# Graph layer on one core: z stores issued by ScalarE instead of SyncE, and 20 instead of 15 gathers fetched row by row

**Profiler page.** How to read it: one execution, slowest core, us unless ns; L and a number is a source line. 1 busy time by engine, 2 the same in 40 slices (tenths; PEclk the granted TensorE clock), 3 DMA queues, 4 the chain that set the end, 5 groups by cost and what they waited for, 6 DMA issues and landing times.

```text
span 2300.8 us, 55994 instructions
## 1 busy us (share of the span) xinstructions
PE 2137.6 (93%) x14141; PEld 1563.3 (68%) x14141; DVE 1923.2 (84%) x3707; ACT 1260.7 (55%) x1934; POOL 1595.6 (69%) x1647
## 2 busy tenths in 40 slices
PE   5799999999999999999999999999996799999996
PEld 4567666767666676667666666667664688888883
DVE  6779888988888888889888888889875688888886
ACT  5556555555555555556555555555542455555554
POOL 5777777777777777777777777777777455555543
PEclk9999999999999999999999999999997799999997
DMA  7555555655555565555555555555554677777741
GB/s 206 167 175 180 183 182 169 188 169 182 187 183 175 176 188 169 182 178 182 179 182 183 173 181 187 170 182 186 174 171 149 241 251 251 256 244 254 246 160 56
DMA packets 180264, 431.13 MB, mean 187 GB/s; under 512 B 38666, under 2 KB 67978, under 8 KB 180023
## 3 DMA queue, kind: packets, MB, share of 16 engines
q1 hardware_dynamic: 132664, 336.44, 43.0%
q0 software_dynamic: 44512, 91.15, 15.2%
q10 hardware_dynamic: 2848, 0.92, 0.2%
HBM read 318.71 MB, written 109.66 MB: 186 GB/s over the span
## 4 chain that ended last, share of the span: by engine, by line
POOL 56%; PE 21%; issue 19%; DMA 2%; DVE 1%; ACT 1%; DVEq 0%; POOLq 0%; SPq 0%; ACTq 0%
POOL edge_buf L698 56%; PE ps L934 8%; PE ps L923 8%; PE ps L944 2%; DMA edge_buf<-p_table,src_idx 2%; PE ps L998 1%; PE ps L999 0%; DVE edge_buf L1210 0%; PE ps L871 0%; ACT edge_buf L1195 0%; DMA w_all<-in_L_gnn_w 0%; ACT edge_buf L1197 0%; PE ps L887 0%; PE ps L886 0%; PE ps L851 0%
## 5 line engine op out<-in xcount | busy, mean ns | idle before, releaser
L698 POOL DMA_INDIRECT edge_buf<-p_table,src_idx x1391 | 1322.4, 951 | 434.2 <-issue 418.8
L1065 ACT ACTIVATE edge_buf<-ps,vecs 128x512 f32<-128x512 f32 x391 | 268.8, 688 | 721.4 <-PE ps L871 678.8
L1281 DVE TENSOR_SCALAR node_hot_a<-ps,node_id 128x512 fp32r<-128x512 f32 x571 | 406.4, 744 | 54.1 <-PE ps L887 52.8
L1281 DVE TENSOR_SCALAR node_hot_c<-ps,node_id 128x512 fp32r<-128x512 f32 x566 | 402.8, 744 | 49.8 <-PE ps L887 46.1
L851 PE MATMUL ps<-edge_buf,wT 128*128 128x512 f32 x708 | 396.1, 642 | 2.8 <-ACT edge_buf L1065 2.7
L871 PEld LDWEIGHTS ps<-ident,edge_buf 128*128 128x128 f32 x1401 | 171.1, 144 | 312.6 <-DMA edge_buf<-p_table,src_idx 186.9
L733 POOL TENSOR_SCALAR edge_buf<-edge_buf,bn_k 128x1024 f32<-128x1024 f32 x196 | 234.1, 1195 | 206.9 <-PE ps L923 193.6
L1147 ACT ACTIVATE edge_buf<-ps,minus_one 128x1024 f32<-128x1024 f32 x196 | 217.9, 1112 | 190.9 <-PE ps L923 190.9
L871 PE MATMUL ps<-ident,edge_buf 128*128 128x128 f32 x1401 | 221.4, 281 | 94.0 <-DMA edge_buf<-p_table,src_idx 93.4
L1281 DVE TENSOR_SCALAR node_hot_b<-ps,node_id 128x512 fp32r<-128x512 f32 x380 | 273.8, 744 | 37.9 <-PE ps L887 37.9
L1269 DVE BATCH_NORM_STATS2 stats<-edge_buf 128x6 f32<-128x512 f32 x384 | 262.6, 684 | 26.7 <-ACT edge_buf L1065 26.7
(11 more groups left out here) (125 smaller groups left out, 2937.5 us busy)
## 6 DMA issues: line engine op xcount, KB each, us to landing
edge_buf<-in_edge_attr SPq DMA_DIRECT2D x130, 768.0 KB
z_edges<-edge_buf SPq DMA_DIRECT2D x130, 768.0 KB
edge_buf<-z_edges SPq DMA_DIRECT2D x130, 768.0 KB, 4.3
win_rows<-p_table SPq DMA_DIRECT2D x1920, 0.5 KB
edge_buf<-p_table,src_idx POOLq DMA_INDIRECT x1391
edge_buf<-p_table ACTq DMA_DIRECT2D x1280, 0.5 KB
w_all<-in_src SPq DMA_DIRECT2D x37, 256.0 KB
p_table<-x_sb SPq DMA_DIRECT2D x7, 448.0 KB, 2.7
```

Source lines behind the costliest of these rows:

```text
L698: pool.indirect_dma_start(out=g_buf[0:rows, r % U, k * C:(k + 1) * C], out_offset=None, in_=p_dram[:, :], in_offset=bass.IndirectOffsetOnA ...
L1065: act.activation(z_buf[:, n % EB, 0:edges], bank[:, 0:edges], ACT.Identity, bias=vecs[:, 5:6]).then_inc(saved, 1)
L1281: dve.tensor_scalar(node_hot[order % RING], src_bank[j % 2], node_id[:, a:a + 1], None, ALU.is_equal).then_inc(node_hot_dve, 1)
```

**Timings so far.**

| | us |
|---|---|
| time, median of 3 | 2305.76 (2304.03 to 2305.95) |
| profiled execution, its own time | 2302.57 |
| span of the profile | 2300.8 |
| TensorE busy | 2137.6 (93%) |
| VectorE busy | 1923.2 (84%) |
| GpSimd busy | 1595.6 (69%) |
| ScalarE busy | 1260.7 (55%) |
| mean granted TensorE clock | 0.976 |

**Task.**

```python
h = relu(layernorm(x))                                  # 6250 x 128
h = concat([h[src], edge_attr], axis=1) @ w1.T + b1     # 200000 edges x 128, called z below
h = elu(batchnorm(h))
agg = segment_sum(h, dst) / max(count(dst), 1)          # dst is sorted
out = concat([relu(layernorm(x)), agg], axis=1) @ w2.T + b2
return x + elu(batchnorm(out))
```

**Modification.** The store of a z chunk is now issued by ScalarE, in the first step of the next chunk, right behind the copy of transposed edges of that step; the tail's store stands behind ScalarE's loop. SyncE has no z stores any more. A row-fetched gather is spread over six chunks instead of eight (21 or 22 rows per chunk instead of 16), which makes 20 such gathers instead of 15; the register loads of a chunk's node numbers are made at once, ahead of its first half. ScalarE's own row fetches stay.

```diff
@@ -121,8 +121,8 @@
         return [(j * NT + a, j, a) for j, g in enumerate(PICKED) for a in range(NT)
                 if g - (GAP - 1) + a * GAP // NT == step]
 
-    ROW_CHUNKS = 8
-    ROW_BATCH = P // (2 * ROW_CHUNKS)
+    ROW_CHUNKS = 6
+    ROW_FIRST = [P * part // ROW_CHUNKS for part in range(ROW_CHUNKS + 1)]
     ROW_K = K - 1
     BY_ROWS = [next(n for n in range((f + 1) * ROW_CHUNKS * H + 8, GROUPS) if n not in PICKED)
                for f in range(FULL // H // ROW_CHUNKS - 1)]
@@ -472,16 +472,6 @@
                 wait(sp, e_turned, c * H - EB + H)
                 sp.dma_start(e_buf[:, half * H:(half + 1) * H, :], e_full[:, c * H:(c + 1) * H, :]).then_inc(e_in[half], 16)
 
-            def z_complete(n):
-
-                wait(sp, q_saved, regular_to(n))
-                wait(sp, picked_saved, picked_to(n))
-
-            def store_z(c):
-                half = c % 2
-                z_complete(c * H + H)
-                sp.dma_start(z_dram[c, :, :], z_buf[:, half * H:(half + 1) * H, :].rearrange("p a b -> p (a b)")).then_inc(z_out[half], 16)
-
             def load_bases():
 
                 sp.wait_ge(base_ready, 1)
@@ -503,23 +493,26 @@
                 sp.dma_start(row_idx[:, f % 2, :], row_src[BY_ROWS[f]:BY_ROWS[f] + 1, ROW_K, :],
                              allow_slow_non_contiguous=True).then_inc(row_idx_in[f % 2], 16)
 
+            row_nodes = {}
+
             def fetch_rows(c, half):
 
                 f, part = divmod(c - 2, ROW_CHUNKS)
                 if not 0 <= f < len(BY_ROWS):
                     return
-                first = (part * 2 + half) * ROW_BATCH
-                if first == 0:
-                    sp.wait_ge(p_out, 16 * LTURNS)
-                    sp.wait_ge(row_idx_in[f % 2], 16 * (f // 2 + 1))
-                    if f >= 2:
-                        sp.wait_ge(q_ready, BY_ROWS[f - 2] + 1)
-                _, nodes = nc.values_load_multi_w_load_instructions(
-                    row_idx[0:1, f % 2, first:first + ROW_BATCH], engines=(mybir.EngineType.SP,), min_val=0, max_val=N - 1,
-                    skip_runtime_bounds_check_because="node numbers are below N")
-                for i, node in enumerate(nodes):
-                    p = first + i
-                    sp.dma_start(win_rows[p:p + 1, f % 2, :], p_dram[ds(node, 1), :]).then_inc(rows_in[f % 2], 16)
+                first, end = ROW_FIRST[part:part + 2]
+                middle = (first + end) // 2
+                if half == 0:
+                    if part == 0:
+                        sp.wait_ge(p_out, 16 * LTURNS)
+                        sp.wait_ge(row_idx_in[f % 2], 16 * (f // 2 + 1))
+                        if f >= 2:
+                            sp.wait_ge(q_ready, BY_ROWS[f - 2] + 1)
+                    _, row_nodes[c] = nc.values_load_multi_w_load_instructions(
+                        row_idx[0:1, f % 2, first:end], engines=(mybir.EngineType.SP,), min_val=0, max_val=N - 1,
+                        skip_runtime_bounds_check_because="node numbers are below N")
+                for p in range(first, middle) if half == 0 else range(middle, end):
+                    sp.dma_start(win_rows[p:p + 1, f % 2, :], p_dram[ds(row_nodes[c][p - first], 1), :]).then_inc(rows_in[f % 2], 16)
                 if part == ROW_CHUNKS - 1 and half == 1 and f + 2 < len(BY_ROWS):
                     load_row_indices(f + 2)
 
@@ -549,18 +542,9 @@
                     if BY_ACT[f - 2] // H + 2 == c:
                         sp.wait_ge(q_ready, BY_ACT[f - 2] + 1)
                         load_act_indices(f)
-                if c >= 2:
-                    store_z(c - 2)
                 fetch_rows(c, 1)
             sp.wait_ge(e_turned, FULL - H)
             sp.dma_start(e_buf[0:TAIL_ROWS, 0, :], e_tail).then_inc(e_in[0], 16)
-            store_z(CHUNKS - 2)
-
-            def store_rest():
-                store_z(CHUNKS - 1)
-                z_complete(GROUPS)
-                sp.dma_start(z_dram[CHUNKS, :, 0:TAIL_E], z_buf[:, 0, 0:TAIL_E]).then_inc(z_out[0], 16)
-
 
             def all_z_stored():
                 sp.wait_ge(z_out[0], 16 * (CHUNKS // 2 + 1))
@@ -572,7 +556,6 @@
                     for landed in z_out:
                         sp.wait_ge(landed, 16 * U)
                 if isinstance(it, int) and it == 0 and c == 2:
-                    store_rest()
                     all_z_stored()
                     sp.wait_ge(z_counted, GROUPS)
                 wait(sp, lin_ready, (it - 1) * PU + -(-(c * H + H) // 2))
@@ -1119,11 +1101,28 @@
                     p = first + i
                     act.dma_start(act_rows[p:p + 1, f % 2, :], p_dram[ds(act_nodes[f, batch][i], 1), :]).then_inc(act_rows_in[f % 2], 16)
 
+            def z_complete(n):
+
+                wait(act, q_saved, regular_to(n))
+                wait(act, picked_saved, picked_to(n))
+
+            def store_z(c):
+                half = c % 2
+                z_complete(c * H + H)
+                act.dma_start(z_dram[c, :, :], z_buf[:, half * H:(half + 1) * H, :].rearrange("p a b -> p (a b)")).then_inc(z_out[half], 16)
+
+            def store_tail():
+
+                z_complete(GROUPS)
+                act.dma_start(z_dram[CHUNKS, :, 0:TAIL_E], z_buf[:, 0, 0:TAIL_E]).then_inc(z_out[0], 16)
+
             act.wait_ge(vec_in, 16 * 6)
             keep_eT(0)
             for n in range(GROUPS):
                 if n + 1 < GROUPS:
                     keep_eT(n + 1)
+                if n > 0 and n % H == 0:
+                    store_z(n // H - 1)
                 for block_next in blocks_of(n + 1):
                     match_nodes(*block_next)
                 fetch_rows(n, 0)
@@ -1136,6 +1135,7 @@
                         spread_sources(j)
                     if n == g - GAP - 1:
                         spread_sources_16(j)
+            store_tail()
 
 
             def exponent(it, q, groups, rows):
```

**Estimate beforehand.** The prediction took GpSimd's stream of gathers to bound the edge stage. Five gathers fewer at 1.26 us each save 6.3 us, so 2305.8 - 6.3 = 2299.5 us, with a range of 2295.5 to 2304.0.

**After the run.** The kernel now needs 5.4% more time.

The change made the kernel slower: 2431.91 us (2426.76 to 2436.03) against 2305.86 us, a ratio of 1.0541 with a 95% interval of 1.0525 to 1.0556. The profiled execution took 2426.76 us, its span 2424.9 us. ScalarE's last eviction of z ended 1911.9 us after the start of the span instead of 1790.3, so 121.6 of the 124.1 us that the span grew by lie in the edge stage.

What follows compares the result with a forecast made beforehand.

Steps and rivals of the forecast that it cites:

- SyncE's time per chunk: SyncE in the edge stage: rows, register loads and edge load cost about 11.3 us, against 13.5 us a chunk lasts.
- the register load: SyncE's register load of node numbers: 0.12 us per number, read from a load of eight.
- A second term: SyncE's row DMAs in the edge stage: 0.39 us a row, for 21.3 rows per chunk.
- GpSimd was the bound: Edge stage: GpSimd's stream of gathers binds the kernel; the chain runs through its line for 56% of the span.
- TensorE had room: Edge stage: TensorE waited 60.1 us for gathered rows, so a gather stream shorter by much less is passed on.
- The change of queue was harmless: Stores on ScalarE: one issue, about 0.4 us per chunk, with 45% of its time idle; z traffic unchanged.
- the 6.3 forecast: Five gathers off GpSimd at 1.26 us each take 6.3 us off the path setting the edge stage's end.
- The way to a loss that the prediction named: Edge stage: TensorE held up 0.6 us per chunk and pacing, 13 us added, about 2312 us; chance of slower 0.10.

**Why the prediction was wrong.**

The prediction was that GpSimd's gathers set the pace of the edge stage, that five gathers fewer save 5 x 1.26 = 6.3 us, and that SyncE could take over their rows, since 11.3 us of work per chunk (three groups of 512 edges) fit into 13.5 us. It gave 2299.5 us; the kernel took 2431.91.

**The step that failed was SyncE's time per chunk.** In the trace after the change two edge loads of SyncE lie 14.58 us apart in the mean, against 13.29 before, over the 120 chunks in which it fetches rows. It waited for TensorE only 2.4 us in 1600: it had become the pacemaker. Its last row went out 155.6 us later than before (1808.5 against 1652.9); some of that was made up in the last chunks, which have no rows, and the edge stage ended 121.6 us later. The edge load of each chunk went out late, TensorE waited 146.1 us for edges, where no such wait had shown before, and GpSimd, with less to do, waited 118.9 us for TensorE.

**The mis-sized term was the register load.** The estimate took 0.12 us per node number from a load of eight, so 2.5 us for 21.3; the loads took 512.4 / 120 = 4.27 us in the mean. The price of a number is not one figure. A load of 21 numbers from a 32-byte step took 1.60 us, one of 21 from off such a step 4.47 us (0.21 us a number), and up to 7.56 us where a z store was issued beside it. What the loads took above 1.60 or 1.62, 4.47 (21 numbers) and 4.67 us (22) adds up to about 82 of the 512.4 us, an estimate of the stores' part. The old halves of eight rows all began on such steps, so the trace held no load off a step to read the price from; the new cut, 128 divided by 6, put four of six starts off them. The Trainium skill, "Runtime: NRT & Kernel Launch", section "Instruction fetch mechanics", gives about 200 ns per register for a register load even in bulk, for loads that by the same page come from HBM. Here the numbers come from on-chip memory: the 0.21 us per number off the step are close to that figure, while eight numbers in 0.72 us and 24 in 1.61 us are not, and there the measurement decides.

**That slow register loads are the main cause is shown by two runs.** With the cut points alone moved to 0, 24, 40, 64, 88, 104 and 128, everything else as changed, the register loads took 179.6 instead of 512.4 us in sum, SyncE had 201.2 us to spare, and the kernel took 2299.6 us, 0.26% (0.16 to 0.35%) below the kernel before. With all six starts put off the 32-byte steps, at the same counts, it took 2499.2 us in one run, and the loads of 21 numbers that had taken 1.6 us took 4.5. Only 7 of its 120 loads had a z store beside them, against 47 in the kernel as changed, so the loss does not need a store beside the load.

**A second term was too small but did not decide.** Rows issued one behind the other lay 0.45 us apart in the mean, not 0.39 (the batch that was read was a quick one: inside the batches of the kernel before the mean was already 0.43), so 21.3 rows cost 9.6 us instead of 8.3. With the register load of 4.27 us and the edge load of 0.41 that makes 14.3 of the 14.58 us. With loads of 1.50 us in the mean (179.6 / 120) and the 0.41 us edge load that makes 11.5 us, inside the 13.24 us between edge loads of the run with moved cut points, which paid the same for its rows.

**The other steps held.** GpSimd was the bound and TensorE had room: once SyncE kept pace, GpSimd stood in the chain again, and the kernel came out 4.2 us below the kernel before by the medians (2303.8 and 2299.6), 6.0 us by the ratio with 3.7 to 8.1 as its interval, beside the 6.3 forecast. The change of queue was harmless, as forecast: with the stores alone moved to ScalarE the kernel took 2304.1 us against 2303.8, a ratio of 1.0002 (0.9991 to 1.0013). The way to a loss that the prediction named, stores on a second queue beside the edge loads with late rows and a longer ScalarE step, was therefore not what happened. The stores seem to matter once the loads are slow: beside a store a load of 21 numbers off the step took 6.4 us in the median instead of 4.47. No run had slow loads and the stores left on SyncE, so the stores' part in the loss is not shown by a run of its own.

**What to carry to other kernels.**

A queue that feeds the pacemaker needs a budget of its own, with its register loads in it: in this profile they are not busy time and stand in no timeline row, only in the gap before the next DMA. When a batch is cut anew, look at where each piece starts as well as how long it is, and keep the starts of register loads on 32-byte steps; an uneven but aligned split (24, 16, 24) beat the even one (21, 21, 22) by 132 us here (2299.6 against 2431.9). And take a price per item from a row only for items of the same form.

**What the runs showed of the hardware.**

- A register load of SyncE from on-chip memory took 0.72 us for 8 numbers, 1.16 for 16 and 1.61 for 24 when it began on a 32-byte step of its row and no z store was issued beside it. One of 21 took as long as one of 24, so here the price went by eights begun, 0.44 us each after the first. Off the step it took 4.47 us for 21 and 4.67 us for 22, about 0.21 us each, whether the start lay 8, 20 or 28 bytes past the step. Starts 16 bytes past it were not tried.
- Such a slow load is open to other traffic for longer: beside a z store 37 loads took 6.4 us in the median, and three apart from one 4.47 to 4.57. Loads on the step were stretched as well: in the kernel before, eight numbers took 0.72 us in the median right behind an edge load and 1.10 us right behind a z store; with the stores moved to ScalarE, the second of these took 0.81. Which resource they share was not separated.
